# Four first projections in plain fp32: a change to the opening of a two-stage attention kernel

## The chip, the cores and the metric

The kernel runs on all 8 cores of one Trainium2 chip (trn2). Each core takes 2 of the 16 batch elements, and the cores do not exchange data. The metric is the device time of the slowest core in microseconds (us).

## The reference

Each core computes, for its 2 batch elements, a self-attention stage (16 heads of 64, 256 positions, model width 128) on a tensor x of 128 x 256 with an injected context u, and then two cross-attention layers (16 heads of 128, 128 context positions plus one bias position) and an MLP. The part that the change touches is the projection at the start of the self-attention:

```python
for i in range(2):                       # positions 0:128 and 128:256 have their own weights
    h = einsum('od,bdl->bol', Wq_list[i], z1ss[:, :, s:e])
    h = h + einsum('od,bdl->bol', Wi_list[i], u1ss[:, :, s:e])
q, k, v = split(concatenate(chunks, axis=2), 3, axis=1)
score = einsum('bndi,bndj->bnij', q + r_w_bias, k) * SCALE
attn_vec = einsum('bnij,bndj->bndi', softmax(score), v)
x = layernorm(einsum('od,bdl->bol', Wo, attn_vec) + bo + z1ss)
```

## The kernel before

All weight products are made to nearly fp32 accuracy from fp32r matmuls. Each fp32 operand is split in two: a high part (ScalarE copies it to fp32r, L481) and a low part (the fp32 value less the high part). The low part of a piece of 1024 columns is made by two engines: VectorE does the first 448 columns (`LO_DVE`, L694) and GpSimd the other 576 (L417). A product is then three matmuls, high by low, low by high, high by high (`three_pass`, L146 to L148). X and u are split in the same way (z_hi, z_lo, u_hi, u_lo: L545, L548, L786, L789).

Weights come in pieces of 512 KB, in the order of the list `PIECES`, through 4 slots `raw`; the first four k/q pieces are halves of 256 KB (`HALVES`). SyncE (SP) issues the loads in order (`load`, L359); a load into a used slot waits until both low parts of the slot's last piece are made.

The self-attention runs over 8 pairs of heads and 2 batch elements: 16 steps s, pair p = s // 2. TensorE (PE) in a step makes the scores (`scores0`, L973), a projection, the transposes of the step before (`transposes0`, L988), the weighted values of the step before that (`weighted0`, L1003) and further projections. ScalarE (ACT) makes the exponentials (L573), VectorE the row maxima (L805), the reciprocals (L814) and the normalisation of head A of the pair (L818); GpSimd (POOL) normalises head B (L445). A projection job has a name: ("k0", p) and ("q0", p) are the k and q of pair p; ("v0", half, c, b) is the value product of a half of the heads, position chunk c and batch element b, so that two jobs share one value piece ("v0", half, c). Results are emptied from PSUM by ACT (k0h L497, q0h L495, values L500) and, for the low parts of k and q, by VectorE (L708, L704).

Each engine works through its own list in the order in which the code writes it, and waits on semaphores. Ahead of the steps there are five jobs (`AHEAD`): k of pair 0, q of pair 0, k of pair 1, and the two value jobs of piece ("v0", 0, 0). Steps 0 and 1 then have, beside the scores, value job (0, 1, 0) with q of pair 1, and value job (0, 1, 1) with k of pair 2. Before the first job PE does 9 dummy fp32 matmuls (`keep_warm`, L1027). A projection waits for its bank: jobs in the steps alternate between two banks, so that each waits until the job two before it has been emptied (`wait_emptied`).

Of the kernel before, what the change touches and what calls it, by code (L numbers as in the profile page):

```python
# [27 lines left out]
P = 128  # L28
# [4 lines left out]
PAIRS = 8  # L33
# [14 lines left out]
SPLIT_AHEAD = HALVES[:3] + [("v0", 0, 0), ("v0", 0, 1)] + HALVES[3:]  # L48
SPLIT_SELF = {0: [("qk", 2)], 1: [("wo0",)], 2: [("qk", 3)], 3: [("v0", 1, 0)], 4: [("qk", 4)], 6: [("qk", 5)],
# [17 lines left out]
PIECES = SPLIT_AHEAD + in_steps(SPLIT_SELF, UNITS) + SPLIT_BRIDGE + in_steps(SPLIT_CROSS[0], STEPS) + SPLIT_BETWEEN  # L67
PIECES += in_steps(SPLIT_CROSS[1], STEPS)
WHOLE = [piece for piece in PIECES if piece not in HALVES]
NUMBER = {piece: i for i, piece in enumerate(PIECES)}  # L70
HELD = ("wo0", "qo")
SHORT = [x for x in PIECES if x[0] not in HELD]
LONG = [x for x in PIECES if x[0] in HELD]
RAW_SLOTS, SHORT_SLOTS, LONG_SLOTS = 4, 5, 4
WARM_UPS, WARM_NORM, WARM_TRANSPOSED = 9, 9, 5
HI_ACT = 1024
LO_DVE = 448

# [10 lines left out]
AHEAD = [("k0", 0), ("q0", 0), ("k0", 1), ("v0", 0, 0, 0), ("v0", 0, 0, 1)]  # L89
SELF_STEPS = [[] for _ in range(UNITS)]  # L90
for _s in range(UNITS):
    _p, _b = divmod(_s, 2)
    if _b == 0 and _p + 1 < PAIRS:
# [3 lines left out]
for _s, _v in ((0, (0, 1, 0)), (1, (0, 1, 1)), (4, (1, 0, 0)), (6, (1, 0, 1)), (8, (1, 1, 0)), (9, (1, 1, 1))):  # L97
    SELF_STEPS[_s].insert(0, ("v0", *_v))
# [58 lines left out]
def build(nc, d, out):  # L157
    with ExitStack() as ctx:
# [45 lines left out]
        k_sb, v_sb = sb("k_sb", [P, H, B, P + 1]), sb("v_sb", [P, B, 2048])  # L204
        q_sb = [from_spare(B, P) for _ in range(2)]
# [19 lines left out]
        shift_in = [sem(f"shift_in{i}") for i in range(2)]  # L225
        (x_in, u_in, small_in, ctx_in, out_bias_in, stored, const, split_hi_act, split_hi_dve, split_lo_dve, split_lo_pool,
# [66 lines left out]
        def wait_split(eng, piece):  # L293

            eng.wait_ge(split_lo_dve, NUMBER[piece] + 1)
            if LO_DVE < PIECE:
                eng.wait_ge(split_lo_pool, NUMBER[piece] + 1)

        def bank_of(n):

            return (PJ + TB + [AVB])[n] if n < len(AHEAD) else PJ[n % 2]

# [43 lines left out]
        @block.sync  # L346
        def _(sp):
            loaded = 0

            def load(count):  # L350

                nonlocal loaded
                for i in range(loaded, min(loaded + count, len(PIECES))):
                    if i >= RAW_SLOTS:
                        sp.wait_ge(split_lo_dve, i - RAW_SLOTS + 1)
                        if LO_DVE < PIECE:
                            sp.wait_ge(split_lo_pool, i - RAW_SLOTS + 1)
                    src = d["w_halves"][HALVES.index(PIECES[i])] if PIECES[i] in HALVES else d["w"][WHOLE.index(PIECES[i])]
                    sp.dma_start(raw[i % RAW_SLOTS][:, 0:columns(PIECES[i])], src).then_inc(raw_in[i % RAW_SLOTS], 16)  # L359
                    loaded = i + 1  # L360

            def load_out_bias(n):

                wait(sp, bias_added, n)
                if n == 0:

                    sp.wait_ge(zu_lo, 2)
                for b in range(B):
# [24 lines left out]
            load_out_bias(1)  # L393
            load(len(PIECES))
            load_out_bias(2)
            for b in range(B):
                sp.wait_ge(y_ready, b + 1)
                sp.dma_start(out[b], X[:, b, :]).then_inc(stored, 16)
            sp.wait_ge(stored, 16 * B)

        @block.gpsimd
        def _(pool):
# [4 lines left out]
            def split(piece):  # L407

                if LO_DVE == PIECE:
                    return  # L410
# [25 lines left out]
            for s in range(UNITS):  # L436
# [28 lines left out]
        def _(act):  # L465
# [85 lines left out]
            for i, job in enumerate(AHEAD):  # L551
                if i + 2 < len(SPLIT_AHEAD):
                    split(SPLIT_AHEAD[i + 2])
                evac(job)

            for s in range(UNITS):
# [10 lines left out]
                for x in range(2):  # L567
# [7 lines left out]
                    ins.then_inc(exp0_done, 1)  # L575
                for job in SELF_STEPS[s]:
                    if job[0] not in ("q0", "k0"):
                        evac(job)
# [102 lines left out]
        def _(dve):  # L681
            def split(piece):
# [10 lines left out]
                cut = slice(0, columns(piece, LO_DVE))  # L693
# [93 lines left out]
            split(SPLIT_AHEAD[0])  # L787
            dve.wait_ge(zu_hi, 2)
            dve.tensor_tensor(u_lo[:], u_raw[:], u_hi[:].bitcast(F32), ALU.subtract).then_inc(zu_lo, 1)  # L789
            split(SPLIT_AHEAD[1])  # L790
            dve.wait_ge(small_in, 16)
            for i, job in enumerate(AHEAD):
                if i + 2 < len(SPLIT_AHEAD):
                    split(SPLIT_AHEAD[i + 2])
                evac(job)

            for s in range(UNITS):
# [22 lines left out]
                for job in SELF_STEPS[s]:  # L820
                    if job[0] == "V":
                        evac(job)
                if s == CONTEXT_STEP:
# [92 lines left out]
        def _(pe):  # L916
            def project(job):
# [5 lines left out]
                if kind in ("k0", "q0"):  # L923

                    first = 512 if kind == "q0" and piece_of(job) not in HALVES else 0
                    for c in range(2):
                        pos = slice(P * c, P * c + P)
                        for src, (m_hi, m_lo) in enumerate(((z_hi, z_lo), (u_hi, u_lo))):
                            if n == 0 and c == 0:

                                pe.wait_ge(zu_lo, src + 1)
# [3 lines left out]
                elif kind == "v0":  # L935
                    _, c, b = at
                    pos = slice(P * c, P * c + P)
# [133 lines left out]
            for job in AHEAD:  # L1071
                project(job)
# [195 lines left out]
```

## Time and profile before

| | |
|---|---|
| median of 3 timed runs | 259.17 us (258.92 to 259.35) |
| the profiled execution's own time | 259.95 us |
| its span, slowest core (core 2) | 258.2 us |
| spans of the 8 cores | 256.1 to 258.2 us |
| PE, VectorE, ScalarE, GpSimd busy | 96%, 73%, 73%, 38% of the span |
| DMA | 30.18 MB, mean 117 GB/s |

The span runs from the first to the last instruction of a core; 1.75 us of the profiled execution's time lie around it (259.95 less 258.2). Views of the trace print an instruction with its start and its duration; a matmul's duration holds a tail that overlaps with the next one, so that the spacing of starts, and not the duration, is what a matmul costs in a stream. In the chain of waits the stretches do not overlap, so there the figure is the cost. An fp32 matmul is two instructions; an fp32r matmul is one. A DMA issue ends long before the data land.

### The profile page before, as it was taken

The page shows a single profiled execution, that of the slowest core. Times are in us where ns is not written, and L with a number is a line of the kernel's source. Part 1 is how long each engine was busy: PE and PEld are TensorE (multiplying, and loading weights), DVE is VectorE, ACT ScalarE, POOL GpSimd, SP SyncE. Part 2 cuts the span into 40 slices and gives each one's busy share as a digit, 9 for nine tenths or more (in the row PEclk, how much of TensorE's full clock was granted, in tenths as well). Part 3 has the DMA queues.
Part 4 walks back from the last instruction along what each step waited for, and adds up shares of the span by engine and source line. Part 5 has one row for each costly group of instructions (what it writes and reads, how often), then busy time and mean ns, then how long its engine had stood idle before and what let it go on. Part 6 is the DMA issues. An engine that isn't in the chain of part 4 may idle for free.

```text
span 258.2 us, 5740 instructions; the slowest of 8 cores (256.1 to 258.2 us)
## 1 busy us (share of the span) xinstructions
PE 246.9 (96%) x1966; PEld 220.3 (85%) x1966; DVE 187.7 (73%) x449; ACT 188.8 (73%) x493; POOL 97.0 (38%) x82
## 2 busy tenths in 40 slices
PE   6769999999999999999999999999999999999895
PEld 6658977887788878789989999999999999998895
DVE  1456886869577987558766887995957899986631
ACT  5359986879576896665887778976678899965490
POOL 1374564243142635423572222534266255510010
PEclk9979999999999999999999999999999999999999
DMA  6977244732201224162583533345354356700001
GB/s 161 272 204 225 102 140 119 109 89 81 84 17 68 81 86 161 18 230 81 124 260 107 165 110 136 102 167 146 119 165 135 112 178 183 91 3 0 3 1 41
DMA packets 10076, 30.18 MB, mean 117 GB/s; under 512 B 1120, under 2 KB 2880, under 8 KB 10048
## 3 DMA queue, kind: packets, MB, share of 16 engines
q1 hardware_dynamic: 9616, 28.25, 37.4%
q10 hardware_dynamic: 432, 1.57, 2.4%
q8 instruction: 16, 0.26, 0.4%
q14 instruction: 12, 0.10, 0.1%
HBM read 29.54 MB, written 0.28 MB: 115 GB/s over the span
## 4 chain that ended last, share of the span: by engine, by line
PE 69%; DVE 11%; ACT 8%; issue 6%; DMA 3%; SPq 1%; POOL 1%; ACTq 0%
PE bank L146 15%; PE bank L148 12%; PE bank L147 12%; PE bank L1003 6%; PE bank L973 6%; PE bank L988 5%; PE bank L1129 3%; DMA raw<-in_w 3%; PE bank L1048 2%; PE bank L1039 2%; ACT v_sb L632 2%; ACT av_hi L626 2%; DVE av_lo L769 2%; DVE v_sb L781 1%; ACT long_hi L481 1%
## 5 line engine op out<-in xcount | busy, mean ns | idle before, releaser
L417 POOL TENSOR_TENSOR short_lo<-raw,short_hi 128x576 fp32r<-128x576 f32 (+1 forms) x34 | 48.4, 1425 | 59.5 <-ACT short_hi L481 57.3
L417 POOL TENSOR_TENSOR long_lo<-raw,long_hi 128x576 fp32r<-128x576 f32 x17 | 25.6, 1508 | 36.3 <-ACT long_hi L481 36.0
L481 ACT ACTIVATE short_hi<-raw 128x1024 fp32r<-128x1024 f32 (+1 forms) x34 | 34.4, 1011 | 3.9 <-DMA raw<-in_w_halves 2.6
L632 ACT ACTIVATE v_sb<-bank,c_nmax 128x129 f32<-128x129 f32 x64 | 23.0, 366 | 13.5 <-DVE c_nmax L878 13.2
L694 DVE TENSOR_TENSOR short_lo<-raw,short_hi 128x448 fp32r<-128x448 f32 (+1 forms) x34 | 27.8, 817 | 5.0 <-ACT short_hi L481 5.0
L445 POOL TENSOR_TENSOR pB<-pB,rsumB 128x512 f32<-128x512 f32 x16 | 17.0, 1061 | 34.7 <-DVE pA L818 34.7
L805 DVE TENSOR_REDUCE nmaxA<-bank 128x2 f32<-128x512 f32 x16 | 11.0, 688 | 15.3 <-PE bank L973 15.2
L781 DVE TENSOR_SCALAR v_sb<-v_sb,c_rsum 128x128 f32<-128x128 f32 x64 | 21.2, 372 | 1.1
L573 ACT ACTIVATE pA<-bank,nmaxA 128x256 f32<-128x256 f32 x32 | 14.9, 470 | 9.4 <-DVE nmaxA L805 9.2
L146 PE MATMUL bank<-q0h,long_hi 128*128 128x256 f32 x64 | 20.5, 321 | 0.6 <-DVE v_sb L719 0.4
L1129 PE MATMUL bank<-k_sb,v_sb 128*128 128x129 f32 x128 | 19.8, 277 | 0.1
L1048 PE MATMUL bank<-v_sb 128*128 128x128 f32 x128 | 19.5, 274 | 0.0
L146 PE MATMUL bank<-c_lo,short_hi 128*128 128x256 f32 x64 | 19.3, 302 | 0.1
L508 ACT ACTIVATE k_sb<-bank,small 128x256 f32<-128x256 f32 x32 | 13.4, 475 | 7.7 <-PE bank L148 7.6
L146 PE MATMUL bank<-short_lo,c_hi 128*128 128x256 f32 x64 | 18.4, 288 | 0.3 <-ACT k_sb L508 0.3
L146 PE MATMUL bank<-long_lo,av_hi 128*128 128x256 f32 x64 | 18.4, 288 | 0.2 <-DVE av_lo L769 0.2
L626 ACT ACTIVATE av_hi<-bank,small 128x256 fp32r<-128x256 f32 x32 | 15.3, 478 | 4.3 <-PE bank L1048 4.3
L769 DVE SCALAR_TENSOR_TENSOR av_lo<-bank,small,av_hi 128x256 fp32r<-128x256 f32 x32 | 15.3, 479 | 4.0 <-ACT av_hi L626 3.6
L481 ACT ACTIVATE long_hi<-raw 128x1024 fp32r<-128x1024 f32 x17 | 18.0, 1062 | 0.0
L147 PE MATMUL bank<-c_hi,short_lo 128*128 128x256 f32 x64 | 18.0, 281 | 0.0
L147 PE MATMUL bank<-q0h,long_lo 128*128 128x256 f32 x64 | 18.0, 281 | 0.0
L148 PE MATMUL bank<-q0h,long_hi 128*128 128x256 f32 x64 | 18.0, 281 | 0.0
(162 smaller groups left out, 866.2 us busy)
## 6 DMA issues: line engine op xcount, KB each, us to landing
raw<-in_w SPq DMA_DIRECT2D x47, 512.0 KB, 3.5
raw<-in_w_halves SPq DMA_DIRECT2D x4, 256.0 KB, 5.0
v_sb<-shift_dram ACTq DMA_DIRECT2D x2, 512.0 KB, 4.7
u_raw<-in_out_biases SPq DMA_DIRECT2D x6, 128.0 KB, 7.7
shift<-shift_dram SPq DMA_DIRECT2D x1, 512.0 KB, 7.1
shift<-shift_dram ACTq DMA_DIRECT2D x1, 512.0 KB, 5.5
X<-in_x SPq DMA_DIRECT2D x1, 256.0 KB, 3.9
u_raw<-in_u SPq DMA_DIRECT2D x1, 256.0 KB, 4.1
```

The lines of the kernel that those rows point to most:

```text
L146: pe.matmul(out, w_hi, m_lo, start=start, stop=False, skip_group_check=skip)
L147: pe.matmul(out, w_lo, m_hi, start=False, stop=False, skip_group_check=skip)
L148: return pe.matmul(out, w_hi, m_hi, start=False, stop=stop, skip_group_check=skip)
L417: pool.tensor_tensor(lo[:, cut], raw_of(piece)[:, cut], hi[:, cut].bitcast(F32), ALU.subtract).then_inc(split_lo_pool, 1)
L481: act.activation(hi[:, cut], raw_of(piece)[:, cut], ACT.Copy).then_inc(split_hi_act, 1)
L626: act.activation(half_of(av_hi, u), weighted(u), ACT.Identity, bias=param(ly, BIAS_V, h - 4, 1)).then_inc(av_hi_ready, 1)
L632: ins = act.activation(cp[u % 3][:, b, :], SB[u % 2][:, 256 * b:256 * b + P + 1], ACT.Exp, bias=c_nmax[:, u % 3, b:b + 1], accum_out=c_sum ...
L694: dve.tensor_tensor(lo[:, cut], raw_of(piece)[:, cut], hi[:, cut].bitcast(F32), ALU.subtract).then_inc(split_lo_dve, 1)
L769: dve.scalar_tensor_tensor(half_of(av_lo, u), weighted(u), param(ly, BIAS_V, h - 4, 1), half_of(av_hi, u).bitcast(F32), ALU.add, ALU.subtr ...
L781: ins = dve.tensor_scalar(row, row, c_rsum[:, i, b:b + 1], None, ALU.mult)
L1048: ins = pe.matmul(weighted(u)[:, P * b:P * b + P], v_sb[:, b, P * (h - 3):P * (h - 3) + P], cpT[u % 2][:, b, :], start=True, stop=True)
L1129: ins = pe.matmul(SB[u % 2][:, 256 * b:256 * b + P + 1], q_sb[u % 2][:, b, :], k_sb[:, h - 1, b, :], start=True, stop=True)
```

## The change

The four k/q jobs of pairs 0 and 1 now all come ahead of the steps, and each is made by plain fp32 matmuls from the unsplit weights (which land in a part of v_sb that is free until later), X and u. So their four pieces are not split any more. X and u are still split, since the value jobs and the later k/q jobs need it. All four value jobs of the first half move into steps 0 (piece c = 0) and 1 (piece c = 1). The two value pieces have their low parts made by VectorE alone, over all 1024 columns. The first is split among the four jobs ahead; the second is split in step 0 behind the exponentials (ACT) and behind the normalisation (VectorE). The piece of the output weights (wo0) is split later in step 1, behind the exponentials and the normalisations, and the piece of pair 2's k and q in step 1 in place of step 0. There are 7 dummy matmuls at the start, and 5 new ones between the X half and the u half of the first job. The load of the context moves from before the steps to step 6 of SP's list, and its bias loads wait also for the four jobs.

```diff
-SPLIT_AHEAD = HALVES[:3] + [("v0", 0, 0), ("v0", 0, 1)] + HALVES[3:]
-SPLIT_SELF = {0: [("qk", 2)], 1: [("wo0",)], 2: [("qk", 3)], ...
+DIRECT = HALVES
+SPLIT_AHEAD = [("v0", 0, 0)]
+SPLIT_LATE = {0: [("v0", 0, 1)], 1: [("wo0",)]}
+DVE_ALONE = [("v0", 0, 0), ("v0", 0, 1)]
+SPLIT_SELF = {1: [("qk", 2)], 2: [("qk", 3)], ...
...
-WARM_UPS, WARM_NORM, WARM_TRANSPOSED = 9, 9, 5
+WARM_UPS, WARM_LOAD, WARM_NORM, WARM_TRANSPOSED = 7, 5, 9, 5
...
-AHEAD = [("k0", 0), ("q0", 0), ("k0", 1), ("v0", 0, 0, 0), ("v0", 0, 0, 1)]
+AHEAD = [("k0", 0), ("q0", 0), ("k0", 1), ("q0", 1)]
...
-for _s, _v in ((0, (0, 1, 0)), (1, (0, 1, 1)), ...
+for _s, _v in ((0, (0, 0, 1)), (0, (0, 0, 0)), (1, (0, 1, 1)), (1, (0, 1, 0)), ...
...
+        direct = [v_sb[:, 1, 512 * i:512 * i + 512] for i in range(len(DIRECT))]
...
             sp.dma_start(X[:], d["x"].rearrange("b d l -> d b l")).then_inc(x_in, 16)
-            load(1)
+            load_direct(0)
             sp.dma_start(u_raw[:], d["u"].rearrange("b d l -> d b l")).then_inc(u_in, 16)
-            load(1)
+            load_direct(1)
             sp.dma_start(small[:], d["small"]).then_inc(small_in, 16)
-            load(len(SPLIT_AHEAD) - 2)
-            load(1)
+            load_direct(2)
+            load_direct(3)
+            load(RAW_SLOTS)
...
-            sp.dma_start(c_raw[:], d["ctxT"]).then_inc(ctx_in, 16)
-            load(2)
...
                     load_out_bias(0)
+                    sp.dma_start(c_raw[:], d["ctxT"]).then_inc(ctx_in, 16)
...
@@ ACT, and in the same order VectorE @@
-            split(SPLIT_AHEAD[0])
             act.activation(u_hi[:], u_raw[:], ACT.Copy).then_inc(zu_hi, 1)
-            split(SPLIT_AHEAD[1])
+            evac(AHEAD[0])
             act.wait_ge(small_in, 16)
...
+            evac(AHEAD[1])
+            evac(AHEAD[2])
+            split(SPLIT_AHEAD[0])
+            evac(AHEAD[3])
...
                     ins.then_inc(exp0_done, 1)
+                for piece in SPLIT_LATE.get(s, []):
+                    split(piece)
                 for job in SELF_STEPS[s]:
                     if job[0] not in ("q0", "k0"):
                         evac(job)
...
@@ PE @@
+            def project_direct(job):
+
+                n, piece = JOB[job], piece_of(job)
+                bank, w = bank_of(n), direct[DIRECT.index(piece)]
+                pe.wait_ge(direct_in[DIRECT.index(piece)], 16)
+                for src, moving in enumerate((X, u_raw)):
+                    if n == 0:
+                        pe.wait_ge((x_in, u_in)[src], 16)
+                    for c in range(2):
+                        cut = slice(256 * c + P * src, 256 * c + P * src + P)
+                        ins = pe.matmul(bank[:, 256 * c:256 * c + 256], w[:, cut], moving[:, :, P * c:P * c + P],
+                                        start=src == 0 and c == 0, stop=src == 1, skip_group_check=True)
+                    if n == 0 and src == 0:
+
+                        keep_warm(WARM_LOAD)
+                ins.then_inc(proj_done, 1)
...
-                        pe.wait_ge(v0_ready, 1)
+                        pe.wait_ge(q0_ready, 2)
```

## Rows read from the trace of the kernel before

**Rows 1.** Chain of waits of core 2: start us, us on the chain, what.
```profile
3.66 8.49 DMA raw<-in_w
...
12.17 1.07 ACT short_hi L481
13.31 1.86 POOL short_lo L417
...
15.30 0.47 PE bank L146
...
19.88 0.91 PE bank L973 x12
...
21.68 0.23 PE bank L146
...
22.37 0.12 PE bank L146
...
26.29 0.87 PE bank L988 x8
...
32.01 1.01 PE bank L1003 x8
...
110.79 0.86 PE bank L1101 x2
```

**Rows 2.** Windows of core 2: stretch, length, busy us per engine, granted clock, DMA share, GB/s.
```profile
9.50:12.50 3.00, 2.62 (x20) 2.45 (x21) 1.62 (x2) 1.45 (x3) 0.81 (x1) 1.00 0.93 298
...
13.30:15.25 1.95, 0.00 (x0) 0.00 (x0) 1.75 (x3) 1.95 (x4) 1.94 (x2) 1.00 0.85 215
15.92:19.33 3.41, 3.41 (x10) 2.64 (x9) 1.25 (x2) 0.60 (x1) 1.91 (x2) 0.50 0.69 205
```

**Rows 3.** Timeline of core 2, PE: start us, us, engine, line, operation.
```profile
1.17 4.21 PE L1027 MATMUL bank<-mean_w,ones 128*128 128x128 f32 x18 [1.17 <-POOL ones L405]
...
32.95 0.39 PE L973 MATMUL bank<-k0l,q0h 64*128 64x256 f32 x2
...
239.25 2.17 PE L1027 MATMUL bank<-mean_w,ones 128*128 128x128 f32 x18
```

**Rows 4.** Timeline of core 2, ACT.
```profile
5.20 0.61 ACT L481 ACTIVATE short_hi<-raw 128x512 fp32r<-128x512 f32 x1
...
9.73 0.63 ACT L481 ACTIVATE short_hi<-raw 128x512 fp32r<-128x512 f32 x1 [1.32 <-DMA raw<-in_w_halves]
...
23.37 0.60 ACT L500 ACTIVATE v_sb<-bank 128x512 f32<-128x512 f32 x1
```

**Rows 5.** Timeline of core 7, ACT: the first value piece.
```profile
12.75 1.06 ACT L481 ACTIVATE short_hi<-raw 128x1024 fp32r<-128x1024 f32 x1 [1.14 <-DMA raw<-in_w]
```

**Rows 6.** Timeline of core 2, VectorE (DVE) and GpSimd (POOL).
```profile
13.27 0.62 DVE L694 TENSOR_TENSOR short_lo<-raw,short_hi 128x448 fp32r<-128x448 f32 x1 [1.17 <-ACT short_hi L481]
...
15.56 0.68 DVE L708 SCALAR_TENSOR_TENSOR k0l<-bank,k0h 128x512 fp32r<-128x512 f32 x1
...
20.82 0.69 DVE L805 TENSOR_REDUCE nmaxA<-bank 128x2 f32<-128x512 f32 x1 [3.65 <-PE bank L973]
...
23.60 0.59 DVE L818 TENSOR_SCALAR pA<-pA,rsumA 128x256 f32<-128x256 f32 x2
...
24.34 1.04 POOL L445 TENSOR_TENSOR pB<-pB,rsumB 128x512 f32<-128x512 f32 x1 [1.38 <-DVE pA L818]
...
25.57 1.43 POOL L417 TENSOR_TENSOR long_lo<-raw,long_hi 128x576 fp32r<-128x576 f32 x1 [0.19 <-ACT long_hi L481]
...
26.61 0.88 DVE L694 TENSOR_TENSOR long_lo<-raw,long_hi 128x448 fp32r<-128x448 f32 x1
...
81.98 0.68 DVE L825 TENSOR_TENSOR c_lo<-c_raw,c_hi 128x512 fp32r<-128x512 f32 x1
82.21 1.35 POOL L445 TENSOR_TENSOR pB<-pB,rsumB 128x512 f32<-128x512 f32 x1 [4.28 <-DVE pA L818]
```

More of the change, by code:

```diff
@@ L66, with lo_dve, pooled @@
 STEPS = H + 4
-PIECES = SPLIT_AHEAD + in_steps(SPLIT_SELF, UNITS) + SPLIT_BRIDGE + in_steps(SPLIT_CROSS[0], STEPS) + SPLIT_BETWEEN
-PIECES += in_steps(SPLIT_CROSS[1], STEPS)
+RING = SPLIT_AHEAD + in_steps({s: SPLIT_SELF.get(s, []) + SPLIT_LATE.get(s, []) for s in range(UNITS)}, UNITS) + SPLIT_BRIDGE
+RING += in_steps(SPLIT_CROSS[0], STEPS) + SPLIT_BETWEEN + in_steps(SPLIT_CROSS[1], STEPS)
+PIECES = DIRECT + RING
 WHOLE = [piece for piece in PIECES if piece not in HALVES]
-NUMBER = {piece: i for i, piece in enumerate(PIECES)}
+NUMBER = {piece: i for i, piece in enumerate(RING)}
 HELD = ("wo0", "qo")
-SHORT = [x for x in PIECES if x[0] not in HELD]
-LONG = [x for x in PIECES if x[0] in HELD]
+SHORT = [x for x in RING if x[0] not in HELD]
+LONG = [x for x in RING if x[0] in HELD]
 RAW_SLOTS, SHORT_SLOTS, LONG_SLOTS = 4, 5, 4
-WARM_UPS, WARM_NORM, WARM_TRANSPOSED = 9, 9, 5
+WARM_UPS, WARM_LOAD, WARM_NORM, WARM_TRANSPOSED = 7, 5, 9, 5
 HI_ACT = 1024
 LO_DVE = 448
+def lo_dve(piece):
+    return PIECE if piece in DVE_ALONE else LO_DVE
+def pooled(count):
+    return sum(piece not in DVE_ALONE for piece in RING[:count])
 def columns(piece, count=PIECE):
@@ L92 @@
     _p, _b = divmod(_s, 2)
-    if _b == 0 and _p + 1 < PAIRS:
+    if _b == 0 and 1 < _p + 1 < PAIRS:
         SELF_STEPS[_s].append(("q0", _p + 1))
@@ L96 @@
         SELF_STEPS[_s].append(("k0", _p + 2))
-for _s, _v in ((0, (0, 1, 0)), (1, (0, 1, 1)), (4, (1, 0, 0)), (6, (1, 0, 1)), (8, (1, 1, 0)), (9, (1, 1, 1))):
+for _s, _v in ((0, (0, 0, 1)), (0, (0, 0, 0)), (1, (0, 1, 1)), (1, (0, 1, 0)), (4, (1, 0, 0)), (6, (1, 0, 1)), (8, (1, 1, 0)), (9, (1, 1, 1))):
     SELF_STEPS[_s].insert(0, ("v0", *_v))
@@ L225, in build @@
         shift_in = [sem(f"shift_in{i}") for i in range(2)]
+        direct_in = [sem(f"direct_in{i}") for i in range(len(DIRECT))]
         (x_in, u_in, small_in, ctx_in, out_bias_in, stored, const, split_hi_act, split_hi_dve, split_lo_dve, split_lo_pool,
@@ L295, in wait_split @@
             eng.wait_ge(split_lo_dve, NUMBER[piece] + 1)
-            if LO_DVE < PIECE:
-                eng.wait_ge(split_lo_pool, NUMBER[piece] + 1)
+            if piece not in DVE_ALONE:
+                eng.wait_ge(split_lo_pool, pooled(NUMBER[piece] + 1))
         def bank_of(n):
-            return (PJ + TB + [AVB])[n] if n < len(AHEAD) else PJ[n % 2]
+            return (PJ + TB)[n] if n < len(AHEAD) else PJ[n % 2]
         def wait_emptied(eng, n):
@@ L352, in load, with load_direct @@
                 nonlocal loaded
-                for i in range(loaded, min(loaded + count, len(PIECES))):
+                for i in range(loaded, min(loaded + count, len(RING))):
                     if i >= RAW_SLOTS:
                         sp.wait_ge(split_lo_dve, i - RAW_SLOTS + 1)
[L356 to L359, printed above, removed]
+                        wait(sp, split_lo_pool, pooled(i - RAW_SLOTS + 1))
+                    src = d["w_halves"][HALVES.index(RING[i])] if RING[i] in HALVES else d["w"][WHOLE.index(RING[i])]
+                    sp.dma_start(raw[i % RAW_SLOTS][:, 0:columns(RING[i])], src).then_inc(raw_in[i % RAW_SLOTS], 16)
                     loaded = i + 1
+            def load_direct(i):
+                sp.dma_start(direct[i], d["w_halves"][i]).then_inc(direct_in[i], 16)
             def load_out_bias(n):
@@ L391, in _ @@
                     load_out_bias(0)
+                    sp.dma_start(c_raw[:], d["ctxT"]).then_inc(ctx_in, 16)
             load(len(SPLIT_BRIDGE) + sum(len(x) for x in SPLIT_CROSS[0].values()))
             load_out_bias(1)
-            load(len(PIECES))
+            load(len(RING))
             load_out_bias(2)
@@ L407, in split @@
             def split(piece):
-                if LO_DVE == PIECE:
+                if piece in DVE_ALONE:
                     return
@@ L575, in _ @@
                     ins.then_inc(exp0_done, 1)
+                for piece in SPLIT_LATE.get(s, []):
+                    split(piece)
                 for job in SELF_STEPS[s]:
@@ L692, in split @@
                 dve.wait_ge(split_hi_act, i + 1)
-                cut = slice(0, columns(piece, LO_DVE))
+                cut = slice(0, columns(piece, lo_dve(piece)))
                 dve.tensor_tensor(lo[:, cut], raw_of(piece)[:, cut], hi[:, cut].bitcast(F32), ALU.subtract).then_inc(split_lo_dve, 1)
@@ L786, in _ @@
             dve.tensor_tensor(z_lo[:], X[:], z_hi[:].bitcast(F32), ALU.subtract).then_inc(zu_lo, 1)
-            split(SPLIT_AHEAD[0])
             dve.wait_ge(zu_hi, 2)
             dve.tensor_tensor(u_lo[:], u_raw[:], u_hi[:].bitcast(F32), ALU.subtract).then_inc(zu_lo, 1)
-            split(SPLIT_AHEAD[1])
+            evac(AHEAD[0])
             dve.wait_ge(small_in, 16)
[L792 to L795, printed above, removed]
+            evac(AHEAD[1])
+            evac(AHEAD[2])
+            split(SPLIT_AHEAD[0])
+            evac(AHEAD[3])
             for s in range(UNITS):
@@ L822, in _ @@
                         evac(job)
+                for piece in SPLIT_LATE.get(s, []):
+                    split(piece)
                 if s == CONTEXT_STEP:
@@ L936, in project @@
                     _, c, b = at
+                    if job == V0_ORDER[0]:
+                        pe.wait_ge(zu_lo, 2)
                     pos = slice(P * c, P * c + P)
@@ L1071, in _ @@
             for job in AHEAD:
-                project(job)
+                project_direct(job)
             pe.wait_ge(small_in, 16)
```

9 lines of the change are left out of this document (2 added, 7 removed).

## The prediction

> **What bounds the kernel now.** I read the chain of waits first. On core 2, the slowest, its first 15 us are a weight landing at 12.15 us, the high part of the first value piece, its low part, and only then the value job at 15.30 [rows 1]. From there to the layer norm at 110.79 the chain is PE, matmul behind matmul. So whatever brings the fourth scores (32.95 us, [rows 3]) forward or back moves the end by as much, as long as PE stays unbroken behind them. The sum is therefore made for that one instant: from 32.95 to the span's end are 225.25 us, and 1.75 us lie around the span.
>
> Next the windows. PE does nothing from 13.30 to 15.25, and from 15.92 to 19.33 the granted clock is 0.50: 1.2 in place of 2.4 GHz [rows 2]. Of the eight cores only this one has 0.50 in that window. It cost core 2 some 1.8 us: two value jobs took 4.58 us (15.30 to 19.88, [rows 1]), while twelve matmuls of 512 columns at 0.23 us each [rows 1] take 2.76. The clock also starts low: 18 dummy matmul instructions take 4.21 us at the start and 2.17 us late in the kernel [rows 3].
>
> **PE work of the new start.** The fp32 product of the layer norm takes 0.86 us for two instructions of 512 columns [rows 1], so 256 columns cost 0.215 us, and a direct job of 8 such instructions 1.72 us. The three-pass job that it replaces has 12 at 0.12 us, 1.41 us [rows 1]; each direct job costs 0.3 us more. Below that I see no reason to go; above, 8 times 0.19 us more if weight loads stopped hiding, which the late fp32 dummies (2.17 us for 18, own loads included, [rows 3]) speak against. What the splits of four half pieces took on ACT, VectorE and POOL goes, but nothing of it stood behind the landing at 12.15.
>
> The 14 dummy instructions end at about 1.17 + 4.21 x 14/18 = 4.45 us; X and the first weights are there at 5.20 [rows 4]. At the high clock: X half 0.86, ten dummies 1.2, u half 0.86, three jobs 5.16: the first scores start at about 13.35 us, in place of 19.81. At the low clock through the X half and the dummies (1.72 + 2.34), at about 15.3.
>
> **The value piece lands later.** One more half piece lies ahead of it in the queue. 262 KB at the 298 GB/s of 9.50 to 12.50 [rows 2] are 0.88 us; half of what the value piece itself took after the third half (9.73, [rows 4], to 12.15, [rows 1]) is 1.21. The DMA share of 0.93 excludes a free ride; 0.8 to 1.2, and I take 0.9, from the full window: landing at 13.05. High part 1.06 [rows 1, 4, 5]: 14.1. VectorE alone on 1024 columns: its 448 took 0.62 us, of which some 0.13 is start-up (an op that had waited for POOL ended 0.49 us after POOL did: 25.57 + 1.43 = 27.00, 26.61 + 0.88 = 27.49, [rows 6]). So 0.13 + 0.49 x 1024/448 = 1.25 us; bounds 1.2 and 1.4 (0.62 x 1024/448). Ready at 15.35, which is 2.3 us after the landing where it was 3.15: the 0.85 us saved and the later landing cancel. Value jobs (0,0,0) and (0,0,1) run 15.4 to 18.2.
>
> **A new wait: the second value piece.** After the low part of the first value piece VectorE has the low part of q of pair 1 (0.68 us, [rows 6]) and then the maxima of step 0, from 16.05. From the maxima to the normalisation of head A are 2.78 us (20.82 to 23.60, [rows 6]): 18.85; the last exponential ends 0.1 earlier. Only then ACT, in its order, makes the high part of the second value piece, to 19.8. VectorE could follow at once, but POOL starts the normalisation of head B 0.74 us after head A's (23.60 to 24.34, [rows 6]) at 19.6 and holds to 20.65. The rows show that two such instructions, with both inputs in SBUF, don't overlap: the 448 columns of 26.61 above, and POOL's 1.04 us became 1.35 where VectorE's 0.68 us instruction of 81.98 was running [rows 6]. So the low part ends at 20.65 + 1.12 = 21.8. If the port were free it would be 21.1; I take 21.8.
>
> PE arrives there at 19.7 (scores of step 1 at 18.8, 0.91 us) and idles 2.1 us. Queued behind that wait on PE are the transposes of step 0, which are ready, and everything else. The maxima of step 1 queue behind the same low part on VectorE: 21.8, last exponential 2.7 later, 24.5.
>
> **A second new wait.** k of pair 2 needs the bank of job (0,1,0), and ACT empties that only behind the exponentials of step 1 and the high part of wo0 (24.5 + 1.06 + 0.60 [rows 4] = 26.15). PE comes to it at 21.85 + 1.39 + 0.87 + 1.39 = 25.5 and idles 0.65 us. Then k 1.41, scores 0.91, q 1.41, transposes 0.87, weighted values 1.01 [rows 1]: the fourth scores at 31.8 us. Against 32.95 that is 1.15 us earlier, but core 2 before held 1.8 us of low clock: without it, 31.15, and the change is 0.65 us slower.
>
> **The clock.** From 18.2 to 21.85 PE works for 0.91 us of 3.65, a thinner stretch than the one of 13.30 to 15.25 that ended in the low clock. I expect the fall on several cores, so on the slowest one. Its row lasts 3.41 us [rows 2], which loses 1.7 us of work; 0.65 goes into the second wait: 1.0 us net, 32.8.
>
> The Trainium skill (TensorE: Matmul & The Clock Gate, "Why this matters for your kernels") warns of idle gaps longer than either of these. By that rule the fall would not come, and the time would be that of the second rival. The trace disagrees: 1.95 us without a matmul, then 0.50 [rows 2].
>
> **The slowest of eight.** The value piece lands at 12.75 on core 7 [rows 5], 0.6 later than on core 2. A clock that rises late (the 15.3 above) lets k and q of pair 1 end 1.9 us later, and ACT takes the value piece behind the former: k done 13.6, emptied 14.2, high part 15.3, low part 16.5, 1.15 later. Fewer dummies and the gap from 4.45 to 5.20 make that likelier. One of eight has either: 1.0 us, 33.8.
>
> **What costs nothing.** The context load moves to step 6 of SP's list, behind the store and load of the shift rows, and is read in step 11, at 81.98 [rows 6]; 262 KB take 0.9 us at the rate above, and without that cover PE would wait at the context's low part. The slots of the two value pieces come free at 15.4 and 21.8, and their next pieces are wanted in steps 2 and 3, after 26 us. The wait for four jobs ahead of the bias loads is met by 15 us. Transposes of step 0 now wait for q of pair 1, ready 7 us earlier. Bias rows are issued earlier on SP.
>
> **The sum.** 33.8 + 225.25 + 1.75 = **260.8 us**. The profiled execution is 0.8 us above the median of 259.17, as its slowest core had the fall; the forecast already has a typical slowest core in it, so it is held against the median: 1.6 us slower, 0.6%.
>
> **Rivals.** (1) PE's earlier start carries through, and no new wait forms. PE then goes from 15.4 with value jobs 2.8, scores at 18.8, then 0.91 + 1.5 + 0.87 + 1.39 + 1.41 + 0.91 + 1.5 + 0.87 + 1.01: fourth scores at 29.2, **256.2 us**. For it: scores start 6 us earlier. Against: it needs the second value piece whole by 19.7, and ACT and VectorE reach it only behind the exponentials. (2) The waits come but no fall and no late rise: 31.8 + 0.6 for the late landing, **259.4 us**, no difference. For it: seven cores show no 0.50 from 15.92 to 19.33. (3) Late landing, late rise and fall on the same core: 31.8 + 1.0 + 0.6 + 1.15 = 34.55, **261.6 us**, and 0.3 more with the upper landing bound. (4) The change doesn't do what it says: fp32 jobs pay their weight loads, 1.5 us each; q ends 6 us later and the value chain with it by some 3 us: over 263 us.
>
> **Chances.** Forecast 0.50, (1) 0.12, (2) 0.20, (3) 0.14, (4) 0.04. The range leaves out (1) and (4): down to 258.8 ((2) with the port free, 0.6 less), up to 262.0 ((3) with the upper bound). A measurement of this kernel tells about 0.2% (0.5 us) from no change: faster 0.13 ((1), and a little of (2) with the port free), same 0.17 (most of (2)), slower 0.70.
>
> **What would show it.** First scores at 13 to 15.5 us; first value job near 15.4 to 16.5, released by VectorE; PE idle of 2 us ahead of job (0,1,0), put down to VectorE's low part, whose row is over 1.5 us long as it waits for POOL; 0.6 us before k of pair 2, put down to ACT; a granted clock of 0.50 somewhere from 21 to 26 us on several cores; from the fourth scores to the end 225 us as before. The forecast is wrong if the second value piece is ready when PE comes, or if PE breaks again behind step 3.

## The result: 262.31 us, 1.1% slower, and the profile after

| | before | after |
|---|---|---|
| median of 4 executions | 259.05 us (258.60 to 259.35) | 262.31 us (261.77 to 262.37, and one of 277.77) |
| ratio without the one of 277.77 us, with its 95% interval | | 1.0108 (1.0079 to 1.0137) |
| the profiled execution's own time | 259.95 us | 262.37 us |
| its span, slowest core | 258.2 us (core 2) | 260.4 us (core 5) |

In some executions several cores hold a granted clock of 0.81 over long stretches and end later, by 17 us and more where it lasts to the end (one execution of the four here; on chip A of the experiments every one, whatever the kernel; on chip B 27 of 28 with the new start and none of 11 of the kernel before), so there I read rows, and spans only of cores without it.

From the page of the kernel after, its span, and busy time, share and instructions of each engine:

```profile
span 260.4 us, 5694 instructions; the slowest of 8 cores (257.0 to 260.4 us)
...
PE 249.5 (96%) x1956; PEld 222.4 (85%) x1956; DVE 186.3 (72%) x445; ACT 186.6 (72%) x489; POOL 90.1 (35%) x76
```

PE's share of the span is what it was. The cores view (span and mean granted clock) has three groups: core 3; cores such as 7, a little over 258; and cores such as 2 and 5, near 260.

```profile
core 2: 259.7 us, clock 0.993
core 3: 257.0 us, clock 0.999
...
core 5: 260.4 us, clock 0.993
...
core 7: 258.1 us, clock 0.993
```

The chain of waits of core 5 (start, us on the chain, what) answers to [rows 1]:

```profile
1.22 4.99 DMA v_sb<-in_w_halves
6.25 2.08 PE bank L952 x4
8.33 2.11 PE bank L1068 x10
10.44 4.33 PE bank L952 x20
14.80 0.60 ACT k0h L520
15.39 0.95 ACT short_hi L504
16.37 1.23 DVE short_lo L718
...
20.82 0.95 ACT short_hi L504
21.80 2.01 DVE short_lo L718
...
34.20 1.01 PE bank L1044 x8
```

On this core, and on the other seven, the value piece's landing is no longer in the chain: in its place are PE's own first jobs, which are slow here. Then come the two value pieces' low parts. The second one takes 2.01 us. After the 1.01 us of weighted values the fourth scores start. The rows of the timeline of core 5 (start, us, engine, line, operation):

```profile
6.25 2.08 PE L952 MATMUL bank<-X,v_sb 128*128 128x256 f32 x4 [1.73 <-DMA v_sb<-in_w_halves]
8.12 2.32 PE L1068 MATMUL bank<-mean_w,ones 128*128 128x128 f32 x10
...
11.14 1.03 PE L952 MATMUL bank<-X,v_sb 128*128 128x256 f32 x4
...
12.87 1.03 PE L952 MATMUL bank<-X,v_sb 128*128 128x256 f32 x4
...
16.42 0.38 PE L1014 MATMUL bank<-k0l,q0h 64*128 64x256 f32 x2
...
21.68 1.04 POOL L466 TENSOR_TENSOR pB<-pB,rsumB 128x512 f32<-128x512 f32 x1 [20.57 <-DVE pA L841]
21.80 2.00 DVE L718 TENSOR_TENSOR short_lo<-raw,short_hi 128x1024 fp32r<-128x1024 f32 x1 [0.27 <-ACT short_hi L504]
...
23.86 0.75 PE L160 MATMUL bank<-short_lo,z_hi 128*128 128x512 f32 x1 [1.92 <-DVE short_lo L718]
...
35.15 0.39 PE L1014 MATMUL bank<-k0l,q0h 64*128 64x256 f32 x2
```

POOL's normalisation runs from 21.68 to 22.72; VectorE's instruction beside it lasts 2.00 us and ends 1.08 us after POOL's. PE waits 1.92 us for it. On core 7 the X half and the dummies read differently:

```profile
5.58 1.13 PE L952 MATMUL bank<-X,v_sb 128*128 128x256 f32 x4 [1.06 <-DMA v_sb<-in_w_halves]
6.55 1.28 PE L1068 MATMUL bank<-mean_w,ones 128*128 128x128 f32 x10
```

1.13 and 1.28 us against 2.08 and 2.32 for the same instructions. I read this as core 5 being still at the lower level, 1.2 in place of 2.4 GHz, and call it a late rise. The reading rests on the durations alone: the windows view gives a granted clock of 1.00 there, as it does over the slow first dummies. Cores 2 and 4 show the same as core 5. The windows view of core 5 (busy us per engine, granted clock, DMA share, GB/s) answers to [rows 2]:

```profile
21.90:23.80 1.90, 0.04 (x2) 0.00 (x0) 1.90 (x2) 1.79 (x3) 0.86 (x2) 1.00 0.00 0
23.95:27.30 3.35, 3.35 (x10) 2.69 (x11) 2.46 (x7) 2.86 (x10) 1.30 (x2) 0.50 0.43 150
```

PE does nothing for 1.9 us, and behind that the granted clock is 0.50. Seven of the eight cores have that fall, from 21.6 to 23.9 us on; core 3 has not, though PE waits 1.91 us there too. In the two other executions near 262 us five cores of eight have the mean granted clock of 0.992 or 0.993 that goes with such a fall here.

From these rows each core's loss splits into two stretches, by the starts of the first and of the fourth scores:

| core | first scores | fourth scores | between | X half | fall |
|---|---|---|---|---|---|
| 3 | 14.19 | 31.73 | 17.54 | 2.02 us | no |
| 7 | 14.12 | 32.82 | 18.70 | 1.13 us | yes |
| 2 | 15.71 | 34.42 | 18.71 | 2.08 us | yes |
| 5 | 16.42 | 35.15 | 18.73 | 2.08 us | yes |

The span less the fourth scores is 225.25 to 225.4 us on all cores, and was 225.25 before. So all of the loss lies ahead of 35 us, and the column "between" tells a wait or a fall from a late start. I use it for every experiment.

### The profile page after: what moved, and what is told of

Read it like the earlier page. It is cut to its first block, busy times and chain, and to the rows that moved or that the text cites. A ratio compares the mean times of both kernels' runs of the same rounds, so it can differ in the third digit from the quotient of the medians.

```text
span 260.4 us, 5694 instructions; the slowest of 8 cores (257.0 to 260.4 us)
## 1 busy us (share of the span) xinstructions
PE 249.5 (96%) x1956; PEld 222.4 (85%) x1956; DVE 186.3 (72%) x445; ACT 186.6 (72%) x489; POOL 90.1 (35%) x76
## 4 chain that ended last, share of the span: by engine, by line
PE 69%; DVE 12%; ACT 10%; issue 6%; DMA 2%; SPq 0%; ACTq 0%
PE bank L160 14%; PE bank L162 11%; PE bank L161 11%; PE bank L1044 6%; PE bank L1029 6%; PE bank L1014 5%; PE bank L1170 3%; PE bank L952 2%; PE bank L1089 2%; PE bank L1080 2%; ACT v_sb L656 2%; DVE short_lo L718 2%; DMA v_sb<-in_w_halves 2%; ACT av_hi L650 2%; DVE av_lo L793 2%
## 5 line engine op out<-in xcount | busy, mean ns | idle before, releaser
L438 POOL TENSOR_TENSOR short_lo<-raw,short_hi 128x576 fp32r<-128x576 f32 x28 | 41.2, 1470 | 48.9 <-ACT short_hi L504 46.7
L656 ACT ACTIVATE v_sb<-bank,c_nmax 128x129 f32<-128x129 f32 x64 | 23.0, 365 | 13.6 <-DVE c_nmax L903 13.1
L504 ACT ACTIVATE short_hi<-raw 128x1024 fp32r<-128x1024 f32 x30 | 31.9, 1064 | 0.0
L718 DVE TENSOR_TENSOR short_lo<-raw,short_hi 128x448 fp32r<-128x448 f32 (+1 forms) x30 | 25.4, 847 | 1.6 <-ACT short_hi L504 1.6
L595 ACT ACTIVATE pA<-bank,nmaxA 128x256 f32<-128x256 f32 x32 | 14.9, 470 | 11.8 <-DVE nmaxA L828 11.6
L160 PE MATMUL bank<-short_lo,c_hi 128*128 128x256 f32 x64 | 18.4, 288 | 0.3 <-ACT k_sb L531 0.3
L160 PE MATMUL bank<-long_lo,av_hi 128*128 128x256 f32 x64 | 18.4, 288 | 0.2 <-DVE av_lo L793 0.2
```

Source lines behind the costliest of these rows:

```text
L160: pe.matmul(out, w_hi, m_lo, start=start, stop=False, skip_group_check=skip)
L438: pool.tensor_tensor(lo[:, cut], raw_of(piece)[:, cut], hi[:, cut].bitcast(F32), ALU.subtract).then_inc(split_lo_pool, 1)
L504: act.activation(hi[:, cut], raw_of(piece)[:, cut], ACT.Copy).then_inc(split_hi_act, 1)
L656: ins = act.activation(cp[u % 3][:, b, :], SB[u % 2][:, 256 * b:256 * b + P + 1], ACT.Exp, bias=c_nmax[:, u % 3, b:b + 1], accum_out=c_sum ...
L718: dve.tensor_tensor(lo[:, cut], raw_of(piece)[:, cut], hi[:, cut].bitcast(F32), ALU.subtract).then_inc(split_lo_dve, 1)
```

## Experiments

**Theory:** the order costs the time. The second value piece is split behind the exponentials and beside POOL's normalisation; PE idles for it, and the clock falls behind the idle. **Rivals:** the clock alone (too little dense work at the start, then the fall), VectorE alone on the value pieces, or the plain fp32 product.

The experiments ran on three chips. Medians in us, with the number of the experiment:

| chip | kernel before | experiments |
|---|---|---|
| A | 264.31 | 1: 262.58; 3: 263.65; 4: 264.83; 5: 263.26 |
| B | 258.95 | 6: 278.22; 7: 274.61; 9: 276.58; 10: 276.71 |
| C | 259.00 | 2: 259.06; 8: 257.83; 11: 262.99; 12: 259.43 |

Only on chip C do I compare these times; the times that were expected on A and B stay untested.

**1 and 2. The second value piece is split ahead of the softmax of step 0.** The same edit on chips A and C.

```diff
-SPLIT_LATE = {0: [("v0", 0, 1)], 1: [("wo0",)]}
+SPLIT_LATE = {1: [("wo0",)]}
-SPLIT_SELF = {1: [("qk", 2)], 2: ...
+SPLIT_SELF = {0: [("v0", 0, 1)], 1: [("qk", 2)], 2: ...
```

> The second value piece is split ahead of the exponentials of step 0 on ACT and ahead of the reciprocals on VectorE, in place of behind them; nothing else differs from the changed kernel. Theory (the wait for that piece's low part costs 2.2 us on PE and brings the low clock with it): PE's idle of 1.9 us ahead of job (0,1,0) goes, no core shows a granted clock of 0.50 after 20 us, the fourth scores come 2.2 to 2.5 us earlier on each core (slowest 35.15 to about 32.7), time 2.3 us lower, about 260.0. Rival (the low clock alone costs, the wait is hidden by the later wait for the emptied bank): 1.1 us lower, about 261.2. Rival (the earlier split only delays the softmax of step 0 by as much): no change.

> The same kernel as e1_early, to have it on cores that keep to the two clock levels. Theory: second value piece's low part 1.23 us and done before PE comes, no wait of PE above 0.7 us between the first value job and k of pair 2, no 0.50 after 20 us; fourth scores 30.2 to 30.8 us on cores whose clock is up before 7 us and 32 to 32.7 where it rises at 9 to 10 us (changed kernel: 32.8 to 33.2 and 34.4 to 35.2).

On chip C: 259.06 us against 259.00 of the kernel before, ratio 0.9992 (0.9979 to 1.0005); spans 254.7 to 257.0. Waits of PE on its slowest core, core 3 (what for; us in total, times, longest), up to 36 us:

```profile
...
PE bank L160 <- ACT v_sb L523: 0.4, 1, 0.4
PE bank L1014 <- ACT pB L595: 0.3, 1, 0.3
PE bank L160 <- DVE short_lo L718: 0.3, 1, 0.3
```

The 0.4 us are for the bank of job (0,1,0), the last 0.3 for the first value piece; for the second one PE no longer waits. The second low part takes 1.21 us there, and no core falls to 0.50 after 20 us; in all 11 executions the mean granted clock of every core is at least 0.998. "Between" is 15.8 on six of the eight cores, and 16.6 on cores 1 and 5, where ACT waits 0.7 us for the first value piece to land. One moved split gives back all of the loss, about 3 us where 2.3 were expected (262.31 less 259.06 on different chips, on which the kernel before takes 259.05 and 259.00; by the two ratios 3.0). On chip A the row is 1.21 to 1.22 us, and the wait is gone.

**3. The idle is filled.** 8 dummies behind the scores of step 1, nothing else.

```diff
                 scores0(s)
+                if s == 1:
+                    for _ in range(8):
+                        pe.matmul(OUT[:, 0:P], ones[:], mean_w[:], start=True, stop=True)
```

> Eight dummy fp32 matmuls of 128 columns (about 1.9 us at the high clock) are put on PE behind the scores of step 1, into a bank that is still unused, where PE idles. The wait stays, the idle is filled. Theory (the idle of 2 us is what lets the clock fall): no core falls to 0.50 after 20 us, the second value piece is as late as before, the fourth scores come 1.0 to 1.1 us earlier on the seven cores that fell (slowest 35.15 to 34.0) and not earlier on core 3's kind, time 1.0 us lower, about 261.3. Rival (the fall has another cause, or costs nothing beside the wait): no change, or up to 0.2 us more.

VectorE's row stays at 2.00 us. Timeline of PE on core 4, the dummies and job (0,1,0):

```profile
19.79 2.42 PE L1120 MATMUL bank<-mean_w,ones 128*128 128x128 f32 x16
21.94 0.53 PE L160 MATMUL bank<-short_lo,z_hi 128*128 128x512 f32 x1
```

The dummies fill the wait, and no core shows 0.50, where all eight do on the same chip without them (experiment 4). On the four cores that were at full clock from 24 us on "between" is 17.3 to 17.7 (18.4 to 18.5 on the others, which are at 0.81 for longer). The fall needs the idle; the wait doesn't need the fall.

**4. Ten dummies at the start in place of seven.**

```diff
-WARM_UPS, WARM_LOAD, WARM_NORM, WARM_TRANSPOSED = 7, 5, 9, 5
+WARM_UPS, WARM_LOAD, WARM_NORM, WARM_TRANSPOSED = 10, 5, 9, 5
```

> Ten dummy matmuls at the start in place of 7. Theory (on the slowest cores, 2, 4 and 5 of the profile, the clock rises only at 9.5 to 10.3 us, as PE idles between the dummies and the first weights): the clock is up before 6.5 us on all cores, the first scores start by 14.7 us on all (16.4 before), the falls near 22 us stay, slowest fourth scores 33.0 to 33.3, time 1.7 us lower, about 260.6. Rival (the first jobs wait for weights and u, so that the clock there doesn't matter, and three more dummies hold the first job up): no change to 0.6 us more.

Timeline of PE on core 4, whose X half took 2.07 us in the kernel after, and then the windows view of core 7:

```profile
1.17 4.64 PE L1068 MATMUL bank<-mean_w,ones 128*128 128x128 f32 x20 [1.17 <-POOL ones L426]
5.60 1.20 PE L952 MATMUL bank<-X,v_sb 128*128 128x256 f32 x4
```

```profile
23.95:27.30 3.35, 3.35 (x14) 2.91 (x13) 2.41 (x7) 2.26 (x6) 1.67 (x2) 0.54 0.80 241
```

The X half takes 1.03 to 1.45 us on all eight cores, and the first scores start at 13.6 to 15.0 (14.7 at the latest was expected) in place of 14.05 to 16.42. All eight still fall to 0.50 from 21.8 to 23.5 us on. The late rise is a cost of its own, and the fall needs no slow start. Ten dummies don't always do it: in experiments 7, 8 and 10, which have ten as well, the X half of single cores still takes 1.5 to 1.9 us.

**5. POOL's normalisation of step 0 is cut to 2 columns of each half.** This leaves out nearly all of head B's normalisation in step 0.

```diff
-                pool.tensor_tensor(probs[1][b][:], probs[1][b][:], factor, ALU.mult).then_inc(normB_done, 1)
+                if s == 0:
+                    pool.tensor_tensor(probs[1][b][:, :, 0:2], probs[1][b][:, :, 0:2], factor[:, :, 0:2], ALU.mult).then_inc(normB_done, 1)
+                else:
+                    pool.tensor_tensor(probs[1][b][:], probs[1][b][:], factor, ALU.mult).then_inc(normB_done, 1)
```

> Left out: GpSimd's normalisation of head B in step 0 works on 2 columns of each row only, so that head's output isn't the reference's. Nothing else differs. Theory (VectorE's low part of the second value piece waits for that GpSimd instruction, as two instructions with both inputs in SBUF don't overlap): its row goes from 2.0 to 1.23 us, PE's idle ahead of job (0,1,0) from 1.9 to about 1.15 us, and with the shorter idle the clock falls on fewer cores; fourth scores 0.7 to 1.3 us earlier, time 0.8 to 1.3 us lower. Rival (1024 columns take VectorE 2 us beside ACT's and PE's traffic): the row stays at 2.0 us, no change.

Timeline of core 5:

```profile
21.30 0.20 POOL L467 TENSOR_TENSOR pB<-pB,rsumB 128x4 f32<-128x4 f32 x1 [20.18 <-DVE pA L844]
21.41 1.23 DVE L721 TENSOR_TENSOR short_lo<-raw,short_hi 128x1024 fp32r<-128x1024 f32 x1 [0.27 <-ACT short_hi L507]
...
22.69 0.55 PE L160 MATMUL bank<-short_lo,z_hi 128*128 128x512 f32 x1 [0.97 <-DVE short_lo L721]
```

VectorE needs 1.23 us instead of 2.00, so 0.77 us of the row was waiting for POOL. PE's wait is 0.97 us, and no core falls to 0.50. What is left of the wait is the split's place behind the exponentials; experiment 1 takes that away.

**6. The changed kernel once more,** as the base of the next three on their chip.

> The changed kernel itself, beside the others on one chip. Theory: as in its first profile, the second value piece's low part takes 2.0 us, PE idles 1.9 us ahead of job (0,1,0), the clock falls to 0.50 behind it on most cores, slowest fourth scores at 34 to 35.2 us; 1.1% slower than the kernel before, 262 us where that takes 259.

The 262 us expected can't be seen in the median of 278.22 us. Cores 2 to 5 (mean granted clock 0.992 to 0.993) have spans of 258.0 to 258.4, fourth scores at 32.62 to 33.05 and the fall on each: the group of core 7 above. Their X half takes 1.13 to 1.73 us, and none of them starts its first scores after 14.5 us.

**7 and 8. Both repairs, and wo0's high part behind the emptying of the value bank.**

```diff
 (the edit of 1 and 2, WARM_UPS = 10, and on ACT:)
-                for piece in SPLIT_LATE.get(s, []):
-                    split(piece)
                 for job in SELF_STEPS[s]:
                     if job[0] not in ("q0", "k0"):
                         evac(job)
+                for piece in SPLIT_LATE.get(s, []):
+                    split(piece)
```

> Three edits of the changed kernel together: the second value piece is split ahead of the exponentials (as in e1_early), 10 dummies at the start (as in e3_warm10), and on ACT the high part of wo0 comes behind the emptying of the two value jobs of step 1, so that k of pair 2 finds its bank empty. Theory (the direct fp32 jobs do save time, and what was lost went into two waits and the clock): no wait of PE above 0.7 us from the first scores on, job (0,1,0) at 19.7 to 20.4 us, slowest fourth scores 30.2 us, 5 us ahead of the changed kernel and 2 ahead of the kernel before; 4.5 us under the changed kernel and 1.5 to 2 us under the kernel before. Rival (the direct jobs give nothing, as the value piece lands later): level with the kernel before.

> The same kernel as e6_early_wo_warm again. Theory: as on its undisturbed cores, fourth scores 28.6 to 30.6 us and spans 254 to 256 us, 2 to 2.5 us below the kernel before, core for core.

On chip B cores 4 to 7 (mean granted clock 1.000) have spans of 253.9 to 255.8, while the median of 274.61 us lies far above the kernel before. On chip C: 257.83 us, ratio 0.9956 (0.9932 to 0.9980), so 1.2 us faster than the kernel before where 1.5 to 2 were expected, and some 4.5 us faster than the changed kernel (on different chips). Waits of PE on core 2 up to 36 us, and the second low part:

```profile
...
PE bank L1014 <- ACT pB L595: 0.3, 1, 0.3
PE bank L160 <- DVE short_lo L718: 0.3, 1, 0.3
```

```profile
17.75 1.21 DVE L718 TENSOR_TENSOR short_lo<-raw,short_hi 128x1024 fp32r<-128x1024 f32 x1
```

"Between" is 15.15 to 15.28 on all cores, and the spans (254.2 to 255.1) lie within 0.9 us: no core falls, and none has first scores after 14.8 us. PE does not wait for the second value piece (the 0.3 are for the first). The wait for the bank of job (0,1,0) (0.4 in experiment 2) is gone as well.

**9. The low parts of the value pieces are shared with POOL again.**

```diff
-DVE_ALONE = [("v0", 0, 0), ("v0", 0, 1)]
+DVE_ALONE = []
```

> The low parts of the two value pieces are shared by VectorE (448 columns) and GpSimd (576), as for all other pieces; nothing else differs from the changed kernel. Theory (VectorE alone helps where the first piece stands on the path to PE, but in step 0 the wait is for GpSimd's normalisation and ACT): the first value job starts 0.8 us later, job (0,1,0) within 0.3 us of where it was; as PE then idles less between the two, the clock falls on fewer cores: time from 1.5 us less to 0.3 us more. Rival (VectorE alone is worth its 0.8 us at both pieces): job (0,1,0) 0.8 to 1.6 us later, time 1 us more.

The profiled execution took 262.56 us, the lowest of seven. Timeline of core 4:

```profile
13.90 1.85 POOL L438 TENSOR_TENSOR short_lo<-raw,short_hi 128x576 fp32r<-128x576 f32 x1 [12.79 <-ACT short_hi L504]
15.85 0.47 PE L160 MATMUL bank<-short_lo,z_hi 128*128 128x512 f32 x1 [0.96 <-issue]
...
19.02 1.40 DVE L718 TENSOR_TENSOR short_lo<-raw,short_hi 128x448 fp32r<-128x448 f32 x1 [0.27 <-ACT short_hi L504]
...
21.79 0.62 PE L160 MATMUL bank<-short_lo,z_hi 128*128 128x512 f32 x1 [2.04 <-POOL short_lo L438]
```

The first value piece is 0.62 us slower so (13.90 + 1.85, against 1.23 by VectorE alone), but PE waits about as long for the second one (2.04 us). "Between" is 19.0 to 19.2 on the six cores with a fall and 17.6 on the two without (the kernel after: 18.7 and 17.5). VectorE alone is no cause of the loss; it gives about 0.4 us on cores with a fall.

**10. Both clock effects removed, the order left.** The edits of 3 and 4 together.

> Both clock repairs without any change of the waits: 10 dummies at the start and 8 dummies in PE's idle behind the scores of step 1. Theory (of the 3 us by which the changed kernel's slowest core is late, the two clock effects are 2.7): no granted clock of 0.50 after 7 us, second value piece as late as before behind the maxima, slowest fourth scores 32.2 us, level with the kernel before (within 0.5 us) and 2.5 us under the changed kernel. Rival (the waits alone carry the loss): less than 1 us under the changed kernel.

On cores 0, 1, 6 and 7 (mean granted clock 0.999 to 1.000): spans 256.7 to 257.7, "between" 17.55 on three of them and 17.73 on core 7. Windows of core 6:

```profile
21.90:23.80 1.90, 1.90 (x14) 1.64 (x13) 1.36 (x4) 1.85 (x9) 0.81 (x1) 1.00 0.69 263
23.95:27.30 3.35, 3.17 (x22) 2.48 (x22) 2.64 (x5) 2.60 (x5) 2.56 (x2) 1.00 0.51 157
```

17.55 is what core 3 shows in the kernel after without its fall (17.54). The spans are about those of the kernel before (256.1 to 258.2). So the wait by itself eats what the fp32 start gains, and the clock makes the 1.1% on top, as far as spans on two chips compare. In two other executions one core each has a mean granted clock of 0.993 and a span of 259.7 or 259.8 us, so a low stretch still came at times; no trace shows where.

**11 and 12. The order alone, without the fp32 products,** and the same with the second split early and wo0 as in 7.

```diff
-DIRECT = HALVES
-SPLIT_AHEAD = [("v0", 0, 0)]
+DIRECT = []
+SPLIT_AHEAD = HALVES + [("v0", 0, 0)]
...
```

The rest of the edit turns the four jobs back into three-pass products of split halves, with 9 dummies at the start and none in the first job.

> The new order alone: the four k/q jobs stand ahead and all value jobs in steps 0 and 1, with VectorE alone and the late splits, as in the changed kernel; but the four jobs are three-pass products of split half pieces with 9 dummies, as in the kernel before. Theory (the loss is the order's: the second value piece waits behind the softmax of step 0; the fp32 product itself gains some 0.6 us, as the low parts of q of pair 1 come that much earlier): VectorE's 2.0 us row again, PE idle ahead of job (0,1,0) 1.3 us or more, maxima of step 0 at 16.7 us on a core whose value piece lands at 13.05, fourth scores 32.4 us and more, time 2 us above the kernel before. Rival (the early start by fp32 jobs, its colder clock and dummies, is what costs): level with the kernel before.

> e9_order with the second value piece split ahead of the exponentials and the high part of wo0 behind the emptying of the value jobs: the order of e6_early_wo_warm with three-pass products. Theory (the fp32 product is worth 0.6 us where the order doesn't hide it): fourth scores 0.5 to 1.2 us behind those of e6_early_wo_warm, 30 to 31 us, spans 1 to 1.5 us below the kernel before. Rival (the gain of e6_early_wo_warm comes from the fp32 jobs): level with the kernel before or above.

262.99 us, ratio 1.0156 (1.0139 to 1.0172), for the order alone, some 4 us above the kernel before where 2 were expected; 259.43, 1.0026 (1.0009 to 1.0043), with the early split and wo0 as in 7, where 1 to 1.5 us below the kernel before were expected. Waits of PE on core 1 of the first one, up to 36 us:

```profile
PE bank L160 <- DVE short_lo L718: 1.9, 1, 1.9
PE bank L160 <- POOL short_lo L437: 1.8, 1, 1.8
PE bank L160 <- DVE u_lo L813: 1.5, 1, 1.5
```

The first line is the wait of the kernel after; it comes with the order and without any fp32 product. The other two are the splits at the start that the fp32 jobs do without. The early split and wo0's place are worth 3.6 us together here (262.99 less 259.43); with the fp32 jobs the split alone is worth about 3. The fp32 jobs with their dummies gain 1.6 us in the early order, more than the 0.6 expected (259.43 less 257.83, which also holds the different count of dummies), and less in the late one (1.0156 against 1.0108, on different chips). The rival that the fp32 product is the loss falls.

## Why the prediction came out as it did

**The loss's place and sign were right, its size too small.** 1.6 us were forecast (260.8, from 258.8 to 262.0), 2.8 came by the ratio. Everything lies ahead of the fourth scores; behind them 225.3 us stayed 225.3.

**The direct job was right; the first scores were early by 0.7.** 1.72 us forecast, 1.73 measured (11.14 to 12.87). On the cores with a high clock the first scores came at 14.05 to 14.64 and not at 13.35, as PE waited for u or for the second job's weights (0.97 us for u on core 1, 0.37 for weights on core 0), which the sum had taken as there. This was not free, as the next step shows.

**The value piece was on time by luck.** On core 1 ACT's high part ends at 14.14 (14.1 forecast), VectorE alone takes 1.23 us (1.25), and it is ready at 15.40 (15.35). But the forecast counts from the landing at 13.05, and on none of the eight cores does ACT wait for that landing. The chain of core 1 has another start:

```profile
1.72 6.08 DMA u_raw<-in_u
...
7.84 4.73 PE bank L952 x20
...
12.60 0.60 ACT k0h L520
13.20 0.95 ACT short_hi L504
...
14.17 1.23 DVE short_lo L718
```

ACT takes the piece right behind the emptying of k of pair 1. By the prediction that job was done at 11.6 (13.35 less the last job's 1.72) and hidden behind the landing; it was done at 12.6, as PE had waited for u. The delay of the direct jobs just filled the gap. So "The value piece lands later" named the wrong path, and from there on every delay of the direct jobs counts in full.

**The new wait was right in its cause and nearly in its size.** The second low part is ready at 21.60 on core 1, 21.8 forecast; the idle is 1.9 us, 2.1 forecast. Experiment 5 shows the port at work: without POOL's instruction the row is 1.23. The Trainium skill (SBUF — State Buffer, "SBUF: two separate sides") describes the port pair of VectorE and GpSimd as an exclusive lock that the first one holds for its whole instruction, where VectorE's has two inputs in SBUF; the trace agrees, with 2.00 us against 1.23.

**The second wait was over-sized.** For k of pair 2, 0.65 us were forecast. Core 3 shows 0.2 and core 5 none, as the low clock stretches the jobs ahead of it. The kernel after shows it as the last of PE's waits on core 3 between 12 and 36 us:

```profile
...
PE bank L1014 <- ACT pB L595: 0.3, 1, 0.3
PE bank L160 <- ACT v_sb L523: 0.2, 1, 0.2
```

Without a fall the fourth scores were forecast at 31.8, and core 3 has 31.73. So this term and the 0.3 us wait for the last exponential, which the sum didn't have, offset each other in part.

**The fall was right.** 1.0 us net forecast; 18.7 less 17.54 is 1.2. Seven cores have it; core 3 has the same idle and no fall, so the idle does not always bring it. By the Trainium skill's rule on idle gaps (TensorE: Matmul & The Clock Gate, "Why this matters for your kernels"), which warns of longer gaps than this one, it would not have come, and the time would have been that of the second rival; the trace disagrees again, with 0.50 behind 1.9 us without a matmul. Experiments 3 and 10 show that the fall needs the idle: with dummies in it no core of the two profiles falls there. The fall is also commoner in the kernel before than the prediction made it. It names core 2 alone, for 15.92 to 19.33 us; five other cores (1, 3, 4, 6 and 7) have 0.50 earlier, between 8.2 and 15.2 us. The windows view of core 1 before:

```profile
9.00:11.50 2.50, 2.50 (x13) 2.45 (x13) 1.38 (x3) 1.23 (x2) 1.66 (x2) 0.50 0.92 284
```

**The step that failed is "The slowest of eight".** It took one of a late landing of the value piece or a late clock, 1.0 us, and put the fourth scores at 33.8. The slowest core had the late clock, dearer than forecast, and with it a delay that the step does not list, the late landing of the first weights: 35.15 against 32.82 on core 7, 2.33 us. Of that 0.67 are the first weights (X half at 6.25 and 5.58). The other 1.66 go with the late rise: from the start of the X half to the start of the u half core 5 takes 4.01 us (6.25 to 10.26) and core 7 2.09 (5.58 to 7.67), 1.92 more, less what core 7 then waited for its loads. Core 2 has the late rise without the late weights: 1.59 us (15.71 against 14.12). I had priced it at 1.15, on the ground that the value piece's landing would hide a part; it hid none, as the landing was not on the path. And it struck three cores of eight, which have the three longest spans (2, 4 and 5). The third rival (34.55 us, with all three on the same core) came nearest to the slowest core, though its late landing was again the value piece's. The sum closes: 260.8 + 1.35 (35.15 less 33.8) + 0.2 (1.97 us around the span, not 1.75) = 262.4, against 262.37.

**The first rival showed what was lost.** It put the fourth scores at 29.2 without a new wait; experiment 8, with wo0 moved and three more dummies as well, has 28.84 to 29.94, and 257.83 us against its 256.2. Its condition, the second value piece whole in time, was a matter of one position in two engines' lists.

What stays open is why core 3 has no fall, and why the clock rose before 6 us on some cores with seven dummies and only behind the dummies of the first job on others: core 3 has no gap in front of its X half and is still slow there, cores 6 and 7 have 1 us and are fast. The clock at the start is read from durations, so another cause of the slow X halves is not excluded.

## What to carry to other kernels

On engines that work through their lists in order, put the preparation of an operand that is needed next ahead of long chains that end later, and not beside another engine's instruction that holds the same port: here one split, moved ahead of one softmax in two engines' lists, was worth about 3 us, more than the four products without splits. When work at the start gets shorter, ask what PE then waits for, and what the clock does behind that wait. With eight cores price the slowest one as having every delay that strikes several cores, and let the dummies reach to the first weights.

## What the hardware did that I had not expected

- With seven dummies the X half took 2.02 to 2.08 us for its four instructions on four of eight cores, and 1.13 to 1.23 on the others; with ten it took 1.03 to 1.45 us on all eight in experiment 4, but up to 1.90 in experiment 7.
- A fall is worth nearly the same 1.1 to 1.2 us on each core that has it ("between" is 18.6 to 18.75 on seven cores, 17.54 without), and 8 dummies in the idle remove it.
- In the order-alone kernel core 1 has two idles of 1.8 and 1.5 us at the start, and a granted clock of 0.50 from 9 to 15 us: its 256-column matmuls start 0.21 us apart up to 15.4 us, and 0.12 behind. Core 2 has idles of 1.0 and 2.1 us there and no such fall.
